# Query and key stacks copied in half as many DMAs, bias vectors loaded late by SyncE, another order of the steps, and idle transposes ahead of 16 TensorE steps

**Profiler page.** One profiled execution on the slowest core, in us unless ns is written; L12 is line 12 of the kernel. 1 busy time (PEld: TensorE's weight loads), 2 busy tenths in 40 slices (PEclk: granted clock), 3 DMA queues, 4 the chain that ended last, 5 costly groups with the idle time before them and its releaser, 6 DMA issues.

```text
span 284.6 us, 5241 instructions; the slowest of 8 cores (282.5 to 284.6 us)
## 1 busy us (share of the span) xinstructions
PE 243.8 (86%) x1636; PEld 208.6 (73%) x1636; DVE 201.1 (71%) x678; ACT 186.5 (66%) x487; POOL 85.6 (30%) x160
## 2 busy tenths in 40 slices
PE   0494899599999999999999999998599986968884
PEld 0293878588788799798887898887468865846673
DVE  1869679977989986977988777969639673443451
ACT  2454778349698876958747537555647976578970
POOL 2271232510214331225376384684503000000000
PEclk9997599869999999999999999999989998687999
DMA  6991000000000000000000000034441334330012
GB/s 154 280 330 51 3 0 0 2 2 0 0 2 1 0 3 0 1 2 0 2 0 0 5 0 0 2 102 103 107 104 43 93 96 103 98 86 2 0 39 74
DMA packets 14545, 13.46 MB, mean 47 GB/s; under 512 B 1937, under 2 KB 14262, under 8 KB 14518
## 3 DMA queue, kind: packets, MB, share of 16 engines
q1 hardware_dynamic: 14432, 13.11, 16.7%
q10 hardware_dynamic: 86, 0.02, 0.0%
HBM read 5.79 MB, written 1.05 MB: 24 GB/s over the span
## 4 chain that ended last, share of the span: by engine, by line
PE 38%; DVE 15%; issue 15%; SPq 10%; ACT 10%; POOL 4%; DVEq 3%; POOLq 3%; DMA 1%; ACTq 0%
PE bankA L1293 10%; SPq L647 10%; PE bankB L1293 6%; PE bankB L1378 4%; PE bankA L1391 3%; ACT PR L835 2%; DVE LG L1056 2%; PE bankB L1520 2%; PE bankA L1499 2%; PE bankA L1413 2%; PE bankB L1391 2%; POOLq L690 2%; PE bankB L1481 2%; ACT PT L861 2%; DVE LG L1065 2%
## 5 line engine op out<-in xcount | busy, mean ns | idle before, releaser
L1378 PE MATMUL bankB<-ident,PR 128*128 128x128 f32 x192 | 31.1, 293 | 7.3 <-DVE SMX L1205 3.9
L861 ACT ACTIVATE PT<-bankB 128x512 f32<-128x512 f32 x48 | 28.1, 592 | 14.1 <-DMA QK<-QL 8.3
L722 POOL TENSOR_TENSOR QK<-EL,ER 128x256 fp32r<-128x256 f32 x24 | 18.2, 777 | 54.4 <-ACT ER L882 54.4
L1378 PEld LDWEIGHTS bankB<-ident,PR 128*128 128x128 f32 x192 | 23.3, 150 | 12.7 <-issue 5.1
L1065 DVE CUSTOM_DVE_ANT_0 LG<-LG,LK 128x256 f32<-128x256 f32 x48 | 21.0, 478 | 7.2 <-ACT LK L827 6.8
L835 ACT ACTIVATE PR<-LG,NMX 128x256 f32<-128x256 f32 x48 | 24.0, 505 | 3.3 <-DVE NMX L1065 3.1
L1481 PE MATMUL bankB<-ER,QK 96*128 96x256 f32 x64 | 16.9, 352 | 8.9 <-ACT PT L861 5.2
L686 POOL TENSOR_TENSOR NM<-zero,MV 128x2 f32<-128x2 f32 x20 | 4.7, 235 | 56.8 <-DVE MV L1025 56.8
L1205 DVE CUSTOM_DVE_ANT_0 LG<-bankB,mask 128x256 f32<-128x256 f32 x32 | 12.3, 421 | 12.3 <-PE bankB L1481 12.2
L804 ACT ACTIVATE HN<-X,NMR,RS 128x256 f32<-128x256 f32 x32 | 17.4, 593 | 5.3 <-POOL NMR L691 5.1
L1205 DVE CUSTOM_DVE_ANT_0 LK<-bankB,mask 128x256 f32<-128x256 f32 x32 | 12.2, 421 | 12.1 <-PE bankB L1481 10.1
(11 more groups left out here) (240 smaller groups left out, 777.0 us busy)
## 6 DMA issues: line engine op xcount, KB each, us to landing
QK<-QH SPq DMA_DIRECT2D x32, 64.0 KB, 2.0
ER<-KH SPq DMA_DIRECT2D x32, 64.0 KB, 2.0
X<-in_x SPq DMA_DIRECT2D x4, 256.0 KB, 7.6
ET<-in_L_gnn_W_heads SPq DMA_DIRECT2D x4, 256.0 KB, 6.7
ET<-in_L_gnn_W_out SPq DMA_DIRECT2D x1, 1024.0 KB, 11.7
QK<-QL SPq DMA_DIRECT2D x16, 64.0 KB, 2.0
ER<-KL SPq DMA_DIRECT2D x16, 64.0 KB, 2.0
out_dram<-ET SPq DMA_DIRECT2D x4, 256.0 KB, 2.6
```

The costliest lines, as they stand in the source:

```text
L861: act.activation(side[s][:, :, :], two(bank), ACT.Copy).then_inc(pvals_up[s], 1)
L1378: last = pe.transpose(bank[:, j * N + t * P:j * N + (t + 1) * P], (PR if r < GATS else PR3)[s][:, t, j * P:(j + 1) * P], ident[:, :])
```

**Starting point.**

- time, median of 3 runs: 287.13 us (286.31 to 287.87)
- the profiled execution's own time: 286.42 us
- span of its slowest core: 284.6 us (all cores: 282.5 to 284.6)
- busy: TensorE matmul / VectorE / ScalarE / GpSimd: 243.8 / 201.1 / 186.5 / 85.6 us
- mean granted TensorE clock, die 0 / die 1: 0.940 / 0.955
- DMA packets, data moved: 14545, 13.46 MB
- DMA issues of `put`: 96, 64 KB each, 2.0 us from issue to landing
- chain that ended last: TensorE 38%, VectorE 15%, issue 15%, SyncE's queue 10%, ScalarE 10%

**Task.**

```python
h = jnp.maximum(_layernorm(x, axis=-1), 0.0)
x = x + _L0_gnn_ref(h, adj, ...)      # one attention head, 256 wide
h = jnp.maximum(_layernorm(x, axis=-1), 0.0)
x = x + _L1_gnn_ref(h, adj, ...)      # 4 heads, an output head, FFN, layer norm
h = jnp.maximum(_layernorm(x, axis=-1), 0.0)
x = x + _L2_gnn_ref(h, adj, ...)      # messages
h = jnp.maximum(_layernorm(x, axis=-1), 0.0)
# _L3_gnn_ref, 8 heads of 32:
q = split_heads(h @ Wq.T + bq); k = split_heads(h @ Wk.T + bk); v = split_heads(h @ Wv.T + bv)
scores = jnp.einsum('bhqd,bhkd->bhqk', q, k) * scale
scores = jnp.where((adj == 0)[None, None, :, :], -jnp.inf, scores)
out = jnp.einsum('bhqk,bhkd->bhqd', jax.nn.softmax(scores, axis=-1), v)
x = x + out.transpose(0, 2, 1, 3).reshape(b, n, D_MODEL) @ Wo.T + bo
```

**Change tried.**

- `put`: the high and low parts of queries and keys of a slot now lie in one tile, and both stacks in another, so that one DMA fills a 32-row block of both stacks. A slot has 2 steps `put` of 6 DMAs in place of 4 of 6; both wait for the keys. The heads have another place in the stack (`place_of`).
- Loads: the third slot's `x` comes before the second weight set; the bias vectors (`rows`, 9 DMAs) are issued by SyncE behind the weights, no longer by ScalarE at the start; ScalarE's queue issues the four attention vectors alone. The transposes that use them follow (`aturn` 1 now behind the weights' turns).
- Order: other durations, arrival times and weights for `interleave`.
- `keep_busy`: ahead of 16 steps TensorE makes 142 transposes of the identity (`WARM`), whose result nobody reads, in a bank that is unused at that point of the order. They have no wait of their own.

The diff, cut:

```diff
-         "vs": ("A", 478, 588), "score": ("P", 270, 400), "smax": ("D", 691, 777), "sprob": ("A", 985, 1088),
-         "put": ("S", 2700, 4700)}
+         "put": ("S", 4000, 6100)}
...
-    "A": [("acols", 0), ("split0", 0), ("whi", 0), ("acols", 1), ("split1", 0), ("split1", 1), ("split1", 2), ("split1", 3),
-          ("arows5", 0), ("whi", 2), ("whi", 3), ("whi", 4), ("whi", 5), ("whi", 6), ("whi", 7), ("gbet", 0)] +
+    "A": [("acols", 0), ("split0", 0), ("whi", 0), ("split1", 0), ("split1", 1), ("split1", 2), ("split1", 3),
+          ("arows5", 0), ("whi", 2), ("whi", 3), ("whi", 4), ("whi", 5), ("whi", 6), ("whi", 7), ("acols", 1), ("gbet", 0)] +
          [("split5", c) for c in range(H1)],
-    "P": [("aturn", 0), ("spread", 0), ("wturn", 0), ("aturn", 1)] + [("spread", 1 + h) for h in range(H1)] + [("spread", 5)] +
-         [("wturn", n) for n in range(2, 8)] + [("bvo", 0), ("brows", 0), ("brows", 1)],
+    "P": [("aturn", 0), ("spread", 0), ("wturn", 0)] + [("spread", 1 + h) for h in range(H1)] + [("spread", 5)] +
+         [("wturn", n) for n in range(2, 8)] + [("aturn", 1), ("bvo", 0), ("brows", 0), ("brows", 1)],
...
-ARRIVE = {"adjf": 4700, "split0": 4000, "dots0": 4000, "split1": 10800, "dots1": 10800, "split5": 17300, "dots5": 17300,
-          "bvo": 24800}
-ARRIVE_TURN = {0: 4700, 2: 19000, 3: 20200, 4: 21500, 5: 24000, 6: 24000, 7: 25200}
-ARRIVE_ROWS = (2900, 9500)
-ARRIVE_X = (3100, 5900, 12000, 26500)
-
-B_COLS, A1_ROW, AO_ROW, B2G_ROW, B2_ROW, GAM_ROW, BET_ROW, ROWS = 0, 8, 24, 28, 30, 32, 34, 36
+ARRIVE = {"adjf": 5900, "split0": 4100, "dots0": 4100, "split1": 12500, "dots1": 12500, "split5": 17600, "dots5": 17600,
+          "bvo": 22800}
+ARRIVE_TURN = {0: 5900, 2: 18400, 3: 19000, 4: 19700, 5: 21000, 6: 21000, 7: 22200}
+ARRIVE_ROWS = (3400, 23000)
+ARRIVE_X = (3250, 7100, 8300, 23500)
+
+A1_ROW, AO_ROW, A_ROWS = 4, 20, 24
+B2G_ROW, B2_ROW, GAM_ROW, BET_ROW, ROWS = 8, 10, 12, 14, 16
...
-TOGETHER = 34107342
+TOGETHER = 75083023
...
-FAVOUR = (7232361, 16606832, 10071567, 10595819)
+FAVOUR = (-13313501, 11548393, -7814977, -4943717)
...
@@ -228,19 +230,17 @@
     add(("klo", 0), ("ks", 0))
     add(("v", 0), ("k", 0), ("qlo", 0))
     add(("vs", 0), ("v", 0))
-    add(("put", 0), ("qlo", 0))
-    add(("put", 1), ("klo", 0), ("put", 0))
-    add(("put", 2), ("put", 1))
-    add(("put", 3), ("put", 2))
+    add(("put", 0), ("klo", 0))
+    add(("put", 1), ("put", 0))
     for h in range(H3):
-        add(("score", h), ("smax", h - 1) if h else ("put", 1), ("put", 3) if h == H3 // 2 else None, ("spvals", h - 2) if h > 1 else None)
+        add(("score", h), ("smax", h - 1) if h else ("put", 0), ("put", 1) if h == H3 // 2 else None, ("spvals", h - 2) if h > 1 else None)
         add(("smax", h), ("score", h), ("smax", h - 1) if h else ("v", 0), ("sprob", h - 2) if h > 1 else None)
         add(("sprob", h), ("smax", h), ("spturn", h - 1) if h else None)
         add(("spturn", h), ("sprob", h), ("smax", h + 1) if h + 1 < H3 else None,
             (("spturn", h - 1) if h % 2 else ("smix", h // 2 - 1)) if h else ("v", 0))
         add(("spvals", h), ("spturn", h))
         if h % 2:
-            add(("smix", h // 2), ("spvals", h), ("vs", 0), ("put", 3))
+            add(("smix", h // 2), ("spvals", h), ("vs", 0), ("put", 1))
     add(("rinv", GATS), ("sprob", H3 - 1))
     add(("oturn", 0), ("rinv", GATS), ("spvals", H3 - 1))
     add(("oT", 0), ("oturn", 0))
...
-BANK_USES = ([(("aturn", 0), [("acols", 0)]), (("spread", 0), [("dots0", 0)]), (("wturn", 0), [("whi", 0)]),
-              (("aturn", 1), [("acols", 1)])] + [(("spread", 1 + h), [("dots1", h)]) for h in range(H1)] +
+BANK_USES = ([(("aturn", 0), [("acols", 0)]), (("spread", 0), [("dots0", 0)]), (("wturn", 0), [("whi", 0)])] +
+             [(("spread", 1 + h), [("dots1", h)]) for h in range(H1)] +
              [(("spread", 5), [("arows5", 0)])] + [(("wturn", n), [("whi", n), ("wlo", n)]) for n in range(2, 7)] +
-             [(("wturn", 7), [("whi", 7)]), (("bvo", 0), [("bob", 0)]), (("brows", 0), [("bias", 0)]),
+             [(("wturn", 7), [("whi", 7)]), (("aturn", 1), [("acols", 1)]), (("bvo", 0), [("bob", 0)]), (("brows", 0), [("bias", 0)]),
               (("brows", 1), [("gbet", 0)])])
+
+
+def place_of(head):
+
+    return head // 4 * 4 + head % 2 * K + head // PAIR % K
 
 
...
+WARM = {(SETUP, "aturn", 0): 27, (SETUP, "wturn", 0): 12, (0, "proj", 0): 8, (1, "pturn", 0): 23,
+        (SETUP, "wturn", 4): 13, (2, "pturn", 5): 3, (1, "down", 0): 3, (1, "spturn", 0): 5, (1, "score", 2): 1,
+        (2, "score", 0): 2, (0, "score", 2): 4, (3, "score", 2): 1, (3, "spturn", 1): 16, (3, "spturn", 5): 10,
+        (3, "score", 7): 5, (0, "spturn", 7): 9}
+SPARE = {("turn", LN0): (1, 0, ("proj", 0)), ("turn", LN1): (0, 0, ("proj", 1)), ("turn", LN2): (1, 0, ("msg", 0)),
+         ("turn", LN3): (0, 0, ("q", 0)), ("dst", 0): (1, 0, ("pturn", 0)), ("dst", 5): (1, 0, ("pturn", 5)),
+         ("eturn", H1): (0, 0, ("up", 0)), ("up", 0): (1, 0, ("down", 0)), ("down", 0): (0, 0, ("turn", LN2)),
+         ("nbr", 0): (1, 0, ("turn", LN3)), ("smix", 0): (0, 3 * P, ("smix", H3 // 2 - 1)), ("wo", 0): (0, 0, None)}
+
+
+def spare_banks(order):
+
+    unused = {(s, ("first", 0)): (s, 1, 0, ("proj", 0)) for s in (1, 2)}
+    found = {}
+    for x in order:
+        s, step = x
+        if STEPS[step[0]][0] != "P":
+            continue
+        found[x] = list(unused.values())[-1][:3] if unused else None
+        unused = {key: use for key, use in unused.items() if (use[0], use[3]) != x}
+        if s != SETUP and step in SPARE:
+            bank, col, end = SPARE[step]
+            unused[x] = s, bank, col, end
+    return found
+
...
-        KL, X = at_one_address("KL", "X", [T, D])
+        PARTS4, PLAIN4 = at_one_address("PARTS", "PLAIN", [4 * K, N])
+        QH, QL, KH, KL = ([v[:, j * K:(j + 1) * K, :] for v in PARTS4] for j in range(4))
+        PR, X = ([v[:, j * K:(j + 1) * K, :] for v in PLAIN4] for j in (2, 3))
+        PT2 = [v[:, 0:K, :] for v in PLAIN4]
...
-        QK, VAL = at_one_address("QK", "VAL", [4 * K, N])
+        STACKS, UNDER = at_one_address("STACKS", "UNDER", [2 * H3, N])
+        QK, ER = ([v[:, j * H3:(j + 1) * H3, :] for v in STACKS] for j in range(2))
+        VAL, ET = ([v[:, j * H3:(j + 1) * H3, :] for v in UNDER] for j in range(2))
...
         NMX = per_slot("NMX", [T])
-        QH, PT2 = at_one_address("QH", "PT2", [T, N])
-        QL = per_slot("QL", [T, N], f32r)
...
-        KH, PR = at_one_address("KH", "PR", [T, N])
...
-        ER, ET = at_one_address("ER", "ET", [H1 * K, N])
...
-        def walk(handlers):
+        spare = spare_banks(order)
+
+        def walk(handlers, keep_busy=None):
 
             for s, (name, arg) in order:
                 if name in handlers:
+                    if keep_busy:
+                        keep_busy(s, name, arg)
                     handlers[name](s, arg)
...
-        PUTS = 12
+        PUTS = 6
...
-        w_counts = {n: 16 * c for n, c in {"adj": 1, "W0": 1, "a0": 2, "rows": 11, "Wq": 1, "Wk": 1, "Wv": 1, "W2": 1, "Wo": 1,
+        w_counts = {n: 16 * c for n, c in {"adj": 1, "W0": 1, "a0": 4, "rows": 9, "Wq": 1, "Wk": 1, "Wv": 1, "W2": 1, "Wo": 1,
...
                 load_x(1)
+                load_x(2)
                 load("W1", *((raw1[:, h, :, :], tiles(W1[h])) for h in range(H1)))
-                load_x(2)
                 load("W5", (raw5[:, :, :], tiles(WO1)))
                 for n, w in (("Wq", Wq), ("Wk", Wk), ("Wv", Wv)):
                     load(n, (raw[n], tiles(w)))
                 load("W2", (raw2, tiles(W2)))
                 load("Wo", (raw["Wo"], tiles(Wo)))
+                load("rows", *((brow[row:row + K, :], as_rows(v)) for row, v in
+                               ((0, b1), (6, bv), (B2G_ROW, b2g), (B2_ROW, b2), (GAM_ROW, gam), (BET_ROW, bet))),
+                     *((brow[row:row + K, :].rearrange("o (g n) -> o g n", n=PAIR * DH), by_pair(v)) for row, v in ((2, bq), (4, bk))),
+                     (bo_row, bo.rearrange("(o n) -> o n", o=1)))
                 load_x(3)
                 load("ffn", (wup[:, :, :], tiles(w1)), (wdown[:, :, :], tiles(w2)))
 
                 def put(s, n):
 
-                    heads_in = (first_in, second_in)[n // 2]
                     if n == 0:
-                        sp.wait_ge(taken[s], T_QUERY)
-                    if n == 1:
                         sp.wait_ge(taken[s], T_KEY)
-                    stack, parts = ((QS, (QH, QH, QL)), (KS, (KH, KL, KH)))[n in (1, 2)]
-                    for i in (2 * (n // 2), 2 * (n // 2) + 1):
-                        heads = slice(2 * PAIR * (n // 2) + i % 2, 2 * PAIR * (n // 2) + i % 2 + PAIR + 1, PAIR)
-                        for b, part in enumerate(parts):
-                            sp.dma_start(stack[s][b * DH:(b + 1) * DH, heads, :].bitcast(f32),
```

(81 more changed lines are left out.)

**Forecast.** TensorE was taken to bound the kernel, busy 243.8 of 284.6 us. Idle -5, late clock -3, start -2 and transposes +3 summed to -7 us, so 280.0 us, range 274.5 to 286.0.

**After the run.** The kernel now needs 3.3% less time.

The changed kernel took 277.59 us (median of 4 runs, 277.13 to 278.36) against 287.19 us for the kernel before; the ratio is 0.967 (95% interval 0.9636 to 0.9704), or 9.5 us.

A forecast was written before the change was run, and what follows sets the result against it.

The forecast's parts named there:

- The queue leaves the chain, 5 us of idle time back: Near the end, SyncE's stretch from 227.65 to 251.60 us should need about 12 us, returning 5 of 11.0 us TensorE idle.
- Queries waiting for keys cost nothing: At the stack copies, queries now wait for keys, but the six issues behind them stay as many, so no slot starts later.
- 3 us back by the clock at the end and 2 us at the start, against 3 us of transposes on the path: TensorE: 3 of 6.8 us clock loss returned late, 2 us at the start; 142 transposes (15.5 us) charged 3 us.
- At the start: Stretch from 28 to 35 us, clock 0.50, costing 2.9 us: earlier x, shorter ScalarE queue and transposes return 2 us together.
- The new order counts as nothing: Whole kernel: the refitted order of steps was counted as nothing in the sum.
- The way to 290 us: Rival: half the transposes (7.7 us) fall where TensorE had work, clock does not rise; near 290 us; slower overall 0.08.

**Why the prediction was right.**

The forecast was 280.0 us, 7 us faster, and the kernel took 277.59 us, 9.5 us faster. The direction and the range held, and so did the main mechanism. That the sum came this close is partly luck: some of its sizes were far off, and the errors went in both directions.

**Main cause.** SyncE issued 96 stack DMAs of 0.60 us each, and its queue held the last slots: before, it made the chain that ended last without a break from 227.65 to 251.60 us. With the 48 larger DMAs alone, in the old order, the kernel took 279.96 us (ratio 0.9754), which is 7.1 of the 9.5 us. Splitting the DMAs again, with all else of the change left in, gave 296.19 us, 19 us more, with 15.4 us of TensorE waiting for the stacks in place of 0.4 us.

**The queue leaves the chain, 5 us of idle time back.** The mechanism was right: SyncE's share of the chain went from 10% to 2%. The size was not. With the DMAs alone the span fell by 5.9 us, of which only 2.5 us was idle time; 3.4 us was the same work done faster, as TensorE's waits got shorter and the clock from 242 to 256 us rose from 0.74 to 0.88. The Trainium skill ("TensorE: Matmul & The Clock Gate", "HAM oscillation — how this bites in real kernels") tells of a kernel whose matmul bursts wait for transfers, fall back to the low clock in the wait and begin the next burst slowly; the trace agrees with that picture here, as 0.74 became 0.88 by a shorter queue with no other work added, though from 200 to 214 us the same kernel fell from 0.88 to 0.76.

**Queries waiting for keys cost nothing.** With 48 DMAs it held as far as the runs show: the six issues of a first half ended at 190.9 us, with 96 of them and the queries ahead at 191.5. It says nothing of 96 DMAs. The same wait, in the new order and with 96 DMAs, goes with a kernel of 296 us, slower than the one before; the share of the wait in that is open.

**3 us back by the clock at the end and 2 us at the start, against 3 us of transposes on the path.** The clock was the term that was sized worst, and the path was sized too small as well. Taking the 142 transposes out of the changed kernel cost 4.3 us. By busy and idle times (an estimate from one core of each kernel) they take 18.4 us, not the 15.5 us forecast, since the first 27 run at half the pace; 13.4 us of them fall into idle time and 5.0 us on the path, and the other work of TensorE takes 8.9 us less. Together with the 2.8 us that the same work is shorter without them (243.8 to 241.0), the change gives back 11.7 us of busy time, where 5 us were forecast, against 5.0 us on the path for 3, and 2.1 us of idle time for 5 (40.8 to 38.7, without the transposes). The sum is 8.8 us, the difference of the spans. Of the 4.3 us the later 59 transposes brought 3.0 us: without them the clock was 0.76 from 256 to 270 us, with them 1.00.

**At the start** the clock from 28 to 35 us rose from 0.50 to 1.00; with the new order and loads but no transposes it was 0.76. The first copies of keys went out at 186.2 us in place of 187.7: 1.5 us, where 2 were forecast. All of it goes with the transposes: without them the first stack DMA left at 187.7 us, with the new loads and the new order in place. With these the first product of a weight came at 13.65 us, 2.2 us earlier than before (15.88), but nothing of that was left at the first copy. The earlier x, the shorter ScalarE queue and the new order were not tried apart.

**The new order counts as nothing.** This step failed. With 48 DMAs and no transposes, new order and loads took 281.74 us and the old ones 279.96 us; the intervals of the ratios (0.9781 to 0.9859, 0.9717 to 0.9792) overlap, so alone they bring no gain that is shown, and perhaps a loss. But the transposes need them: in the old order the same 142 made 281.50 us, no gain over 279.96. They gave back 9.4 us there, as much as in the new order, and stood on the path for 10.5 us in place of 5.0. Part of that is seen at the start: in the old order TensorE's first step can run at 3.7 us, the 27 transposes ahead of it hold it until 6.6, and the first product comes 3.2 us later; with the new order and loads that step waits for its load until 6.8 us anyway, and the product comes 0.2 us later. Order, loads and transposes together are worth 2.4 us on top of the DMAs (0.967 against 0.9754, intervals apart), and neither the transposes nor the order with the loads shows a gain without the other. Which part of the new order or the loads does it was not tried.

**The way to 290 us**, with half of the transposes on the path and no higher clock, did not come: 13.4 of their 18.4 us fell into idle time. In the old order its first half did come, with 10.5 of 20.4 us on the path, and its second did not: the clock from 242 to 256 us rose from 0.88 to 1.00, and the kernel ended at 281.50 us.

**What to carry to other kernels.**

Where many small transfers share one issuing queue, count its issues times what one takes (0.60 us here) against the stretch in which their results are wanted, and merge transfers by laying out sources and targets alike. An order and its waits can fit one number of issues and not another: with 96 issues the new order, in which all copies wait for the keys, made a kernel 4% slower than the old one. A wait costs twice, as idle time and as a lower clock for the work behind it: when TensorE idles in pieces of the span with a granted clock below 1, price both. Idle work that holds the clock is worth measuring only in the final order, since the same 142 transposes brought 4.3 us in one order and nothing in another. It is cheap ahead of a step that waits for a load anyway, and dear ahead of one that could run.

**What the runs showed of the hardware.**

- SyncE took 0.59 to 0.60 us (median) to issue a DMA of 64 KB as of 128 KB; landing took 2.0 us for the one and 2.4 to 2.5 us for the other. The Trainium skill ("DMA: Bandwidth & Descriptors", "Anatomy of one DMA — SWDGE (gpsimd) path") fits a DMA that GpSimd issues by a constant of about 2.0 us plus its bytes over 436 GB/s. By that page, as an estimate, 64 KB more would add 0.15 us; here, issued by SyncE, the trace shows 0.4 to 0.5 us more.
- Transposes of the identity that nobody reads changed the granted clock: with them it was 1.00 (2.4 GHz throughout) from 242 to 256 us, and 0.76 without them in the same order.
- The granted clock of the first stretch is not to be read from its row. The changed kernel's row from 0 to 28 us shows 1.00, yet its first 27 transposes go at 0.22 us each and the next 12 at 0.109. In the old order with the 48 DMAs and no transposes the row shows 0.95, yet the first products of 258 columns follow each other by 0.21 us up to 18.4 us, and by 0.12 us from 18.6 us on.
- A saving of time in the clock shows in the busy time, not in the idle time. The kernel with fewer DMAs did the same 1636 matmuls in 240.4 us of busy time in place of 243.8.
